# Cross-attention: one ones-product and one reciprocal for two head pairs, rows copied out by DMA, and four smaller moves

### Which function is being tuned?

```python
x = layer_norm(x, ln_m_g, ln_m_b)             # context, 154 rows
lat = layer_norm(latents, ln_l_g, ln_l_b)     # 512 rows
q = lat @ Wq
k, v = jnp.split(jnp.concatenate([x, lat], axis=1) @ Wkv, 2, axis=-1)
dots = jnp.einsum('bhid,bhjd->bhij', q, k) * dim_head ** -0.5
attn = jax.nn.softmax(dots, axis=-1)
out = jnp.einsum('bhij,bhjd->bhid', attn, v)  # then @ Wout
...
h = jax.nn.gelu(jnp.einsum('ecd,edf->ecf', exp_batches, c_fc), approximate=False)
```

### Which lines change?

In the cross-attention, the ones-product is made once for two head pairs: four products, each with 32 columns of ones instead of 64, fill the four quarters of the PSUM tile. VectorE inverts the tile straight from PSUM into `narrow`, and eight DMAs copy its 32-row blocks, each to two places, into the 64 rows of every head. Both pairs are multiplied one step later; buffers are doubled for it, and the loops of the engines are unrolled to four steps. The last two pairs are made singly, with 64 columns.

Outside of it, in the self-attention stage: the three subtractions `split_rest` move from VectorE to GpSimd; the scaling of the turned rows into `kvf` moves from VectorE to ScalarE; at the stage's end the turning of the last batch's inputs and its moments come ahead of work for the first cross step; and part of the last stores moves from SyncE's queue to ScalarE's. In the expert stage ScalarE takes one GELU of a single column ahead, and its loop over the experts is unrolled.

```diff
+LAST = STEPS // 2 - 1
+QD = DH // 2
...
+        def keep_tail(eng, b):
+            for x in range(2):
+                eng.dma_start(C["vals"][b].rearrange("(s x) p k c -> x s p k c", x=2)[x, :, x * DH:x * DH + TAIL, FULL, :]
+                              .rearrange("s p c -> p s c"),
+                              vout[TAIL * b:TAIL * (b + 1), B * FULL % VOUTS, :].rearrange("p (s x c) -> p x s c", x=2, c=P)[:, x, :, :]
+                              ).then_inc(tail_kept[min(b, 1)], 16)
...
+            def split_rest(k):
+                pool.wait_ge(C["loaded"], 16 * 8)
+                pool.wait_ge(split_high, k + 1)
+                if k < 2:
+                    pool.tensor_tensor(stage_lo[:, k, :, :], (cq[:], ckv[:, 0:HX * DH])[k].rearrange("p (h c) -> p h c", c=DH),
+                                      f(stage_hi[:, k, :, :]), ALU.subtract).then_inc(split_low, 1)
+                else:
+                    pool.tensor_tensor(C["wv_lo"][:], ckv[:, HX * DH:], f(C["wv_hi"][:]), ALU.subtract).then_inc(split_low, 1)
...
                 select(p)
+                if p < 3:
+                    split_rest(p)
...
             sp.wait_ge(stored, 16 * SETUP_STORES)
-            for b in range(B):
-                for x in range(2):
-                    sp.dma_start(C["vals"][b].rearrange("(s x) p k c -> x s p k c", x=2)[x, :, x * DH:x * DH + TAIL, FULL, :]
-                                 .rearrange("s p c -> p s c"),
-                                 vout[TAIL * b:TAIL * (b + 1), n % VOUTS, :].rearrange("p (s x c) -> p x s c", x=2, c=P)[:, x, :, :]
-                                 ).then_inc(tail_kept[min(b, 1)], 16)
-            x1_done.now(sp, B - 1, NT)
-            sp.dma_start(C["x1all"][:, B - 1, :, :], x1[:]).then_inc(x1_kept.sem, 16)
+            for b in range(2):
+                keep_tail(sp, b)
...
             project_values(B - 2, range(V_AT[1], FULL), N)
+            turn_inputs(B - 1)
             X.q_low.now(pe, 1, 1)
             X.max_product(pe, 0, 0)
             X.k_low.now(pe, 1, 1)
             X.max_product(pe, 0, 1)
-            turn_inputs(B - 1)
...
             def inputs_high(b):
+                for k, (lo, hi, g) in enumerate(((0, T, 0), (T, KEYS, 2))):
+                    in_turned.now(act, b, k + 1)
+                    gain, bias = C["gb"][:, g:g + 1], C["gb"][:, g + 1:g + 2]
+                    if b:
+                        kv_low.now(act, b - 1, 3)
+                    if k:
+
+                        kv_pad.done(act.activation(kvf[:, KEYS:KEYS_E], tail_ps[1][:, CTX - 2:CTX], ACT.Identity, bias=bias, scale=gain))
+                    kv_full.done(act.activation(kvf[:, lo:hi], tail_ps[k][:, 0:hi - lo], ACT.Identity, bias=bias, scale=gain))
+                kv_pad.now(act, b, 1)
...
             values_out(B - 1, range(FULL))
+            x1_done.now(act, B - 1, NT)
+            act.dma_start(C["x1all"][:, B - 1, :, :], x1[:]).then_inc(x1_kept.sem, 16)
             values_out(B, (0,), B * TAIL)
             X.row(act, 0, 0)
+            v_out.now(act, B, 2)
+            for b in range(2, B):
+                keep_tail(act, b)
...
-                for k, (lo, hi, g) in enumerate(((0, T, 0), (T, KEYS, 2))):
-                    in_turned.now(dve, b, k + 1)
-                    gain, bias = C["gb"][:, g:g + 1], C["gb"][:, g + 1:g + 2]
-                    if k:
-
-                        tail_step.done(dve.tensor_scalar(kvf[:, KEYS:KEYS_E], tail_ps[1][:, CTX - 2:CTX], gain, bias,
-                                                         ALU.mult, ALU.add))
-                    kv_full.done(dve.tensor_scalar(kvf[:, lo:hi], tail_ps[k][:, 0:hi - lo], gain, bias, ALU.mult, ALU.add))
...
-                if p < 3:
-                    split_rest(p)
...
             sum_rows(B - 1)
-            X.low(dve, 1, 1)
             moments(B - 1)
             norm_rows(B - 1)
+            X.low(dve, 1, 1)
...
-        psum = [m.sb(f"psum{s}", [P, 2, T]) for s in range(2)]
-        oraw = [m.sb(f"oraw{s}", [P, T]) for s in range(2)]
-        den = m.sb("denx", [P, T])
-        rden = m.sb("rdenx", [P, T])
+        psums = [[m.sb(f"psum{s}{k}", [P, 2, T]) for k in range(2 - s)] for s in range(2)]
+        oraws = [[m.sb(f"oraw{s}{k}", [P, T]) for k in range(2 - s)] for s in range(2)]
+        narrow = m.sb("narrow", [P, T])
+        rden = [m.sb(f"rdenx{s}", [P, T]) for s in range(2)]
...
+        spread = Count(m.sem("spread"), 128, 0)
+        norm = Count(m.sem("norm"), 1, 4)
...
-            body(0, 0, 0, first=True)
-            second(1, 1, 0)
-            with eng.Fori(1, STEPS // 2 - 1) as i:
-                body(2 * i, 0, i)
-                body(2 * i + 1, 1, i)
-            body(STEPS - 2, 0, STEPS // 2 - 1, left=1)
-            body(STEPS - 1, 1, STEPS // 2 - 1, left=0)
+            body(0, 0, 0, 0, first=True)
+            second(1, 1, 0, 0)
+            with eng.Fori(0, LAST // 2) as i:
+                for x in range(4):
+                    body(4 * i + 2 + x, x % 2, 2 * i + 1 + x // 2, (1 + x // 2) % 2)
+            body(STEPS - 2, 0, LAST, LAST % 2, left=1)
+            body(STEPS - 1, 1, LAST, LAST % 2, left=0)
...
+        def buffer(bufs, s, k):
+            return bufs[s][k if s == 0 else 0]
...
+                if g is not None:
+                    spread_out(g)
...
+            def spread_out(g):
+
+                recip.now(sp, g, 1)
+                norm.now(sp, 2 * g - 1, 1)
+                for x in range(2):
+                    for k in range(4):
+                        at = x * DH + k // 2 * QD
+                        sp.dma_start(rden[x][k * QD:(k + 1) * QD, :], narrow[at:at + QD, :]).then_inc(spread.sem, 16)
...
+                load(2 * u + 1, 1, u, first=(u == 0))
+            with sp.Fori(2, LAST + 1) as u:
+                load(2 * u, 0, u)
+                load(2 * u + 1, 1, u, g=u - 2)
+            spread_out(LAST - 1)
...
-            def sums(j, s, u, first=False, left=2):
-
-                den_out.before(pool, j, 1, 2)
+            def sums(j, s, u, k, first=False, left=2):
+
+                psum = buffer(psums, s, k)
+                den_done.now(pool, u - 2 + s, 1)
...
-                    den_out.before(pe, n, 1, 3)
+                    if s == 0:
+                        recip.now(pe, un - 2, 1)
...
-            def denominators(j, s, m_of=None):
-                summed.now(pe, j, KC - 1)
-                if m_of is not None:
-                    maxed.now(pe, m_of, 2 * NT - 1)
+            def denominators(g, k, m_of):
+
+                summed.now(pe, 2 * g + 1, KC - 1)
+                maxed.now(pe, m_of, 2 * NT - 1)
+                for x in range(2):
+                    for h in range(2):
+                        at = x * DH + h * QD
+                        last = pe.matmul(den_ps[at:at + QD, :], C["ones"][:, 0:QD], buffer(psums, x, k)[:, h, :],
+                                         start=True, stop=True)
+                den_done.done(last)
+
+            def last_denominators(x):
+
...
                 for h in range(2):
-                    last = pe.matmul(den_ps[h * DH:(h + 1) * DH, :], C["ones"][:, 0:DH], psum[s][:, h, :], start=True, stop=True)
+                    last = pe.matmul(den_ps[head[h], :], C["ones"][:, 0:DH], buffer(psums, x, LAST % 2)[:, h, :],
+                                     start=True, stop=True)
                 den_done.done(last)
...
-                if not first:
-                    denominators(j - 1, o, j + 1 if left else None)
+                if s == 0 and not first:
+                    denominators(u - 1, 1 - k, j + 1)
+                if not left:
+                    last_denominators(0)
...
-            def outputs(j, s):
+            def outputs(j, s, k):
                 o_done.now(act, j, 1)
-                norm.before(act, j, 1, 2)
-                o_out.done(act.activation(oraw[s][:], o_ps, ACT.Copy))
-
-            def den_copy(j):
-                den_done.now(act, j, 1)
-                recip.before(act, j, 1)
-                den_out.done(act.activation(den[:], den_ps, ACT.Copy))
-
...
-                if not first:
-                    den_copy(j - 1)
...
+            def reciprocals(g):
+
+                den_done.now(dve, g, 1)
+                recip.done(dve.reciprocal(narrow[:], den_ps))
+
+            def last_reciprocals(x):
+
+                den_done.now(dve, LAST + x, 1)
+                norm.now(dve, STEPS - 4 + x, 1)
+                recip.done(dve.reciprocal(rden[x][:], den_ps))
+
+            def add_tail(j, u, k):
+
                 o_out.now(dve, j, 1)
-                if s == 0:
-                    tail_out.now(dve, u, 1)
-                    tail_in.done(dve.tensor_tensor(oraw[s][:], otail_ps, oraw[s][:], ALU.add))
+                tail_out.now(dve, u, 1)
+                tail_in.done(dve.tensor_tensor(oraws[0][k][:], otail_ps, oraws[0][k][:], ALU.add))
...
+            def normalise(j, s, u, k):
+
+                if s:
+                    o_out.now(dve, j, 1)
```

(135 more changed lines are left out.)

### What did one profiled run look like?

The page is one execution under the profiler, slowest core; times in us unless marked ns, Lnnn a source line. Parts: engine busy times, 40 slices in busy tenths (PEclk is TensorE's granted clock), DMA queues, the critical chain, the costliest instruction groups (busy, mean ns, idle before and its releaser), DMA issues. The chain is left out here.

```text
span 948.7 us, 16822 instructions
## 1 busy us (share of the span) xinstructions
PE 822.9 (87%) x5552; PEld 513.0 (54%) x5552; DVE 654.7 (69%) x1093; ACT 458.8 (48%) x638; POOL 522.5 (55%) x363
## 2 busy tenths in 40 slices
PE   5868898886799999999999999999999987159970
PEld 4545565654555555555565556555655434158870
DVE  3567878766478878887888788788878547323525
ACT  1544565563456564646565556555655522113221
POOL 5222212120377778786868686868677914725552
PEclk9879999997899999999999999999999999569995
DMA  9970221213501110111011101110110010114324
GB/s 282 231 176 2 78 80 49 79 56 110 179 13 45 56 55 0 55 55 55 0 55 55 55 0 55 55 51 5 55 55 30 4 46 31 51 43 137 97 66 133
DMA packets 78395, 64.91 MB, mean 68 GB/s; under 512 B 5138, under 2 KB 66506, under 8 KB 78232
## 3 DMA queue, kind: packets, MB, share of 16 engines
q1 hardware_dynamic: 72632, 57.28, 21.0%
q0 software_dynamic: 3040, 6.11, 2.0%
q10 hardware_dynamic: 2688, 1.05, 0.5%
HBM read 35.59 MB, written 28.33 MB: 67 GB/s over the span
## 5 line engine op out<-in xcount | busy, mean ns | idle before, releaser
L1242 POOL TENSOR_TENSOR psum<-psum,probsx 128x1024 f32<-128x1024 f32 (+1 forms) x128 | 313.6, 2450 | 11.1
L439 DVE TENSOR_REDUCE halves<-mx 128x2 f32<-128x668 f32 x256 | 212.5, 851 | 72.6 <-PE mx L405 69.5
L1372 ACT ACTIVATE probsx<-sc 128x1024 f32<-128x1024 f32 x192 | 196.0, 1024 | 64.1 <-PE sc L1297 54.5
L1317 PE MATMUL sc<-probsx,v 128*64 128x512 f32 x640 | 154.7, 605 | 2.1 <-ACT probsx L1372 1.1
L1242 POOL TENSOR_TENSOR psum<-probsx 128x1024 f32<-128x1024 f32 x32 | 76.7, 2398 | 112.1 <-ACT probsx L1372 112.1
L1410 DVE RECIPROCAL rdenx<-denx 128x512 f32<-128x512 f32 x32 | 107.3, 3353 | 28.6 <-ACT denx L1382 28.6
L548 POOL TENSOR_SCALAR_AFFINE_SELECT probs<-probs 128x256 f32<-128x256 f32 x64 | 25.6, 412 | 137.1 <-ACT probs L913 137.1
L1317 PEld LDWEIGHTS sc<-probsx,v 128*64 128x64 f32 x640 | 39.2, 136 | 94.9 <-issue 69.6
L405 PE MATMUL mx<-ks,qs 64*128 64x334 f32 x512 | 84.2, 343 | 5.6 <-ACTq L247 5.6
L1291 PE MATMUL sc<-qs,ks 64*128 64x512 f32 x384 | 86.5, 443 | 0.4 <-ACT probsx L1372 0.4
L1295 PE MATMUL sc<-qs,ks 64*128 64x512 f32 x384 | 77.6, 395 | 0.0
(11 more groups left out here) (246 smaller groups left out, 1497.4 us busy)
## 6 DMA issues: line engine op xcount, KB each, us to landing
v<-vals SPq DMA_DIRECT2D x32, 384.0 KB, 3.4
vals<-vout SPq DMA_DIRECT2D x20, 512.0 KB, 3.3
w<-wpair SPq DMA_DIRECT2D x30, 256.0 KB, 4.0
xslots<-empty SPq DMA_DIRECT2D x16, 325.0 KB, 8.4
xe<-xslots SPq DMA_DIRECT2D x8, 325.0 KB, 3.2
yrows<-zero SPq DMA_DIRECT2D x4, 512.0 KB, 7.0
vals<-zero SPq DMA_DIRECT2D x4, 512.0 KB, 6.1
wf<-in_L_ffn_c_fc SPq DMA_DIRECT2D x8, 256.0 KB, 3.5
```

Source lines behind the costliest of these rows:

```text
L439: self.maxed.done(dve.tensor_reduce(self.halves[:, k, t, :], self.mx[k][:, :, 0:HALF], AX_X, ALU.max, negate=True))
L1242: summed.done(pool.tensor_tensor(psum[s][rows, :, :], probs[rows, :, 0, :] if c == 1 else psum[s][rows, :, :], probs[rows, :, c, :], ALU.add))
L1317: last = pe.matmul(o_ps[head[h], :], v[s][:, c, head[h]], probs[:, h, c, :], start=(c == 0), stop=(c == FULL - 1))
L1372: expd.done(act.activation(probs[rows, :, c, :], sc[c % 2][rows, :, :], ACT.Exp, scale=CROSS_SCALE))
```

### How fast was the old version?

| | |
|---|---|
| median of 3 runs | 950.22 us |
| profiled execution's own time, span of its trace | 950.75 us, 948.7 us |
| mean granted TensorE clock | 0.945 of full speed |
| busy: TensorE, VectorE, GpSimd, ScalarE | 822.9, 654.7, 522.5, 458.8 us |
| ones-product, line 1329 | 128 matmul instructions of 618 ns (median) |
| denominators' copy, line 1382 | 32 of 597 ns |
| reciprocal, line 1410 | 32 of 3353 ns |

### What happened to the run time?

The kernel now needs 1.3% less time.

The change makes the kernel faster by 1.3%: 937.94 us, the median of 4 runs (936.99 to 938.64), against 950.54 us of before, measured beside it (948.45 to 950.87). The ratio is 0.9871, with a 95% interval from 0.9854 to 0.9889. The profiled execution took 937.62 us, with a span of 935.9 us.

The account below looks back on a forecast made before the run. The prediction took the cross-attention to wait on its last exponential, not the ones-product, and sought the gain in waits elsewhere: 0.5 + 0.5 + 5 + 4 + 3.5 = 13.5 us less, so 937 us, between 931 and 943.

Parts of the forecast that it names:

- the main cause: Whole kernel: the time comes from the parts outside the cross-attention, 5, 4 and 3.5 us of the 13.5 us.
- the cross-attention's loop: Cross-attention steps: copy and saved reciprocals are off the path, bringing the next keys' subtraction forward a little; 0.5 us.
- its end: End of the cross-attention: the last copy of 0.6 us stands in the last chain; 0.5 us gained.
- VectorE's work early in the self-attention: Self-attention: without the three subtractions on VectorE, and with the scaling on ScalarE, 5 us gained.
- the border between the two stages: Self-attention to cross-attention: earlier moments bring about 2.5 us and shared stores 1.5, so 4 us.
- the experts: Expert loop: three table loads of 1.28 us leave the critical chain, less a little for loading the next rows; 3.5 us.
- The ones-product in the shadow of the last exponential: Cross-attention steps: where the ones-product of 1.08 us is gone, TensorE waits about as long for the last exponential.
- The way to the other side: Cross-attention: eight late or blocking DMAs delay VectorE's subtractions 1.5 us in each of 14 rounds; 958 us; slower had chance 0.04.

### Why was the prediction right, and where its terms were off?

The kernel was forecast at 937 us, between 931 and 943, and took 937.94; the direction, the size and the main cause were right. The terms were 0.5 us for the cross-attention's loop and 0.5 for its end, 5 for VectorE's work early in the self-attention, 4 for the border between the two stages and 3.5 for the experts, 13.5 in all. In the traces they came to 1.8, 0.6, 5.7, 3.6 with another 1.3 behind the border, and 3.6, together 16.6; losses of 3.8 us that no term had brought this back to 12.8. That the sum came out is in part luck.

**The main cause.** The time comes from the moves outside of the cross-attention: the early subtractions, the border and the experts' table loads. With all of them, and the cross-attention stage as it was, the kernel took 939.44 us, a ratio of 0.9877 to before; with the whole change it is 0.9871. The joint ones-product, the reciprocal from PSUM and the copies by DMA alone gave 0.9997 (0.9984 to 1.0011).

**The ones-product in the shadow of the last exponential.** The prediction said that where the product is gone, TensorE waits about as long. It does, for 1.04 us ahead of the value product in a step that has no ones-product. In the 14 such steps between 265 and 725 us it waited 14.5 us in all, and 14 ones-products take 15.1 us. The proof is the kernel of before with its ones-product cut to 8 of its 512 columns: in each step its instructions went from 1.08 to 0.29 us, a wait of 0.82 us came in their place, and the cross steps took 465.91 us against 465.81. That TensorE had no idle time before was no sign that each of its products was on the path; in the step read from the trace of before the product ended at 515.55 us and the exponential at 515.52, and removing one left the other.

**The loop was worth 1.8 us, not 0.5.** The prediction said that the reciprocals saved would bring the subtraction for the next keys forward a little; the mechanism was right and its size too small. Before, VectorE inverted and multiplied for one pair and only then subtracted for the next queries and keys. In every second step the second maxima product, which needs that subtraction, had to wait: the first two products took 0.72 us (at 297.56 us in the trace of before), against 0.57 after (at 288.79). These steps went from 16.70 to 16.57 us (medians of 14), the others stayed at 15.4, and 14 times 0.13 is 1.8 us. The kernel with the cross-attention part alone has the same 16.57. Fifteen of the 32 reciprocals of 3.35 us left VectorE, not the 16 of the prediction (the last two pairs are still inverted singly), and no more than this was on the path. The stage's end, forecast at 0.5 us less, took 0.56 less.

**The early subtractions.** Five us were given to moving three subtractions from VectorE to GpSimd and the scaling of the turned rows from VectorE to ScalarE. The subtractions alone shortened the stretch from the first turn of the row maxima to the seventh from 67.37 to 62.24 us, and the whole change to 61.67. In medians of the whole kernel, though, the subtractions alone gained only 2.6 us (950.43 to 947.79; 1.0 to 3.9 by the interval), about half of the term, and why so little of the stretch's gain shows there stays open. The scaling on ScalarE brought nothing where it was looked for: between the seventh and the twelfth turn, where the inputs of two batches are scaled (at 98 and 145 us in the trace of before), the kernel before took 59.44 us and the one after 59.43. The likely reason, which no run tests alone, is that VectorE needs there what ScalarE makes of the scaled rows: with the scaling on ScalarE it waits for this for 1.05 us instead of 0.16. In the traces the subtractions filled the term without it.

**The border.** Four us were forecast, 2.5 from the earlier moments and the earlier turning of the last inputs and 1.5 from sharing the stores between two queues. The last part of the self-attention stage took 3.62 us less: 2.34 up to the turning of the last inputs and 1.28 behind it. The first is firm, 8.32 us in the three kernels with the new order and 10.65 or 10.66 in the five others. The second isn't: the kernels with the old stores spread over 1 us there, and the nearest is 0.2 us behind. With these moves and the scaling, and nothing else of the change, the kernel took 947.89 us against 950.43 (1.2 to 4.5 us less by the interval). The time up to the second turn of the cross-attention fell by another 1.27 us, which was not forecast. TensorE stood idle for 3.91 us ahead of the first product there instead of 5.57, and the products behind it ran for a shorter time at the lower of its two clocks (1.2 GHz, a granted clock of 0.50): from 248.51 to 253.76 us in the trace of before, where a product lasts 0.66 us instead of 0.40, and from 241.16 to 244.28 after. The traces don't show how much of the 1.27 us that is.

**The experts.** Forecast 3.5 us, measured 3.63 in the traces, and 0.9952 (0.9935 to 0.9968), which is 3.0 to 6.2 us, with this part alone, whose trace has 2.8 us. A table load of 1.28 us stood at the head of each pass of ScalarE's loop; with one between them the products with the second weights of two experts start 10.60 us apart, without it 9.24. The Trainium skill, page "ScalarE: Activation LUTs", section "What ACT_TABLE_LOAD costs", gives 1.283 us for the load and 1.38 more for a drain, 2.66 together, for a switch to another set of functions. The load agrees. The rounds here were only 1.36 us longer, so at most 0.1 us beyond the load was on this path; ScalarE had been idle for 5.79 us ahead of it.

**What was left out of the sum.** The closing stage took 70.04 us instead of 68.04. Its first run of sixteen products with the output weights took 8.73 us instead of 7.03, and the granted clock was 0.66 from 759 to 764 us in the trace after, against 1.00 from 770 to 775 us in the one before. The timelines of TensorE, of the kernel before and of the one after:

```profile
771.02 7.03 PE L1514 MATMUL cps<-oall,wout 128*128 128x512 f32 x16
```

```profile
759.86 8.73 PE L1573 MATMUL cps<-oall,wout 128*128 128x512 f32 x16
```

The same 8.73 us stand in the trace of the kernel with the cross-attention part alone, and in that of the kernel with the self-attention's moves but the subtractions, whose cross-attention is the old one; in the four other variants it is 7.03. So both kernels with the new cross-attention have the slow start, and one of six with the old one. The new cross-attention may bring it, which one trace of each can't show. It would account for the small gain of that part: alone it was 2.5 us faster in its own stage, and 0.5 us faster in the median of the whole kernel. The loss of 0.96 us in the middle of the self-attention needn't be the change's: from the twelfth turn to the product of the last batch's rows the kernel after takes 63.32 us and the one before 62.35, but two kernels whose self-attention is the old one take 63.35 (that with 8 columns of ones) and 63.38 (that with the cross-attention part alone). That these losses and the late start of 0.84 us nearly cancelled the gains that were forecast too small is luck.

**The way to the other side**, to 958 us, was that the eight DMAs that copy the inverted denominators come late, or hold up the loads behind them, and delay VectorE by 1.5 us in each of 14 rounds. They land 2.0 us after issue (median), and in the cross steps between 262 and 722 us no multiplication waited for them and no product for a load; the only wait for them, 6.4 us, stands in the last step, and the stage's end still got 0.56 us shorter.

### What carries over to other kernels?

An engine that is always busy doesn't yet put each of its instructions on the path: look at what else ends just as the next instruction starts, because an operation in the shadow of another's end can be made free without a gain. Look for one-off waits at the start of a stage and at its border, and for a table load at the head of a loop's body; here such places gave 11.7 of 12.3 us by the ratios, with few lines beside those of the cross-attention. Measure the parts of a bundle each alone and all but one together, since the most intricate part may be the one that gives nothing.

### What did the runs show of the hardware?

A multiplication on VectorE that reads both operands from SBUF waits for the GpSimd sum that is under way. The tile views of the normalising multiplication's output, of before and after; the three numbers are the shortest, the median and the longest in ns:

```profile
L1420 DVE TENSOR_TENSOR oall<-oraw,rdenx x32: 692/1264/1700, 278.8 to 768.2; 128x512 f32 x28, 128x512 f32<-128x512 f32 x4
```

```profile
L1467 DVE TENSOR_TENSOR oall<-oraw,rdenx x32: 691/2013/2855, 297.6 to 756.9; 128x512 f32 x28, 128x512 f32<-128x512 f32 x4
```

The last multiplication, with GpSimd idle, takes 0.69 us in both kernels. GpSimd's sums run beside all the others, before as well as after; what changed is where in a sum they start. After, they come in pairs, and the median 2.01 us lies between two groups: the first of a pair starts in the gap between two sums and takes 0.69 us, the second starts just behind the next sum's start and takes 2.85. The second multiplication of a pair and the sum beside it, kernel after:

```profile
298.18 2.85 DVE L1467 TENSOR_TENSOR oall<-oraw,rdenx 128x512 f32 x1
...
297.65 2.83 POOL L1273 TENSOR_TENSOR psum<-psum,probsx 128x1024 f32<-128x1024 f32 x1
```

The sum ends at 300.48 us and the multiplication at 301.03, 0.55 us behind it. The sum itself, which starts while the first multiplication of the pair runs, takes 2.83 us instead of the 2.37 of most. Before, a multiplication at 295.11 us ended at 296.44, 0.54 us behind the end of the sum that was under way. The Trainium skill, page "SBUF — State Buffer", section "Who interferes with whom", says that a VectorE instruction with two SBUF inputs contends with a GpSimd instruction that reads SBUF, and that the ports which the two engines share are locked exclusively. The traces agree: the wait lasts to the end of the sum, and the subtractions of keys, which take one operand from PSUM, stayed at 0.85 us beside the same sums. In the cross steps 29 multiplications took 31.4 us before and 28 took 48.4 us after, so of the 15 x 3.35 = 50 us of reciprocals that left VectorE 17 came back in the multiplications, off the path.

The reciprocal of 128 x 512 took 3.35 us from SBUF and 3.34 from PSUM, so inverting straight from PSUM costs nothing on VectorE, and it saves ScalarE's copy of 0.60 us.

Four products of 32 columns of ones each, to four quarters of the PSUM tile, took 1.07 us, as two of 64 columns to its halves took 1.08. So one slot of the same length does twice the products.
